# Routing tokens to experts by an inverse list and gathers, with fp32 experts and one joint preparation stage

**Profiler page.** The page is one execution under the profiler, slowest core; times in us unless marked ns, Lnnn a source line. Parts: engine busy times, 40 slices in busy tenths (PEclk is TensorE's granted clock), DMA queues, the critical chain, the costliest instruction groups (busy, mean ns, idle before and its releaser), DMA issues.

```text
span 1238.2 us, 19794 instructions
## 1 busy us (share of the span) xinstructions
PE 1086.1 (88%) x6316; PEld 663.2 (54%) x6317; DVE 698.7 (56%) x1033; ACT 651.0 (53%) x1088; POOL 751.5 (61%) x550
## 2 busy tenths in 40 slices
PE   4132199999979999999999999999999999999981
PEld 3122188888855555555555555555555555555530
DVE  7654144444435666665676666666666666566631
ACT  2152155555545555565566556556656655655631
POOL 2277501111115777678777787876878778788692
PEclk9655599999998999999999999999999999999995
DMA  6055111111110001100101101021010111101101
GB/s 221 4 169 153 47 39 47 51 47 47 47 41 3 24 23 28 35 22 24 39 25 37 41 22 25 22 51 29 23 41 23 28 43 31 25 22 44 37 22 34
DMA packets 62327, 53.61 MB, mean 43 GB/s; under 512 B 11488, under 2 KB 49696, under 8 KB 62256
## 3 DMA queue, kind: packets, MB, share of 16 engines
q1 hardware_dynamic: 48368, 39.55, 11.6%
q0 software_dynamic: 4096, 8.40, 2.3%
q10 hardware_dynamic: 9792, 4.72, 1.2%
HBM read 20.13 MB, written 15.73 MB: 29 GB/s over the span
## 4 chain that ended last, share of the span: by engine, by line
PE 66%; issue 2%; POOL 1%; DVE 1%; ACT 0%; POOLq 0%; DVEq 0%
PE o_ps L361 19%; PE st_ps L340 14%; PE m_ps L350 7%; PE st_ps L344 5%; PE st_ps L420 4%; PE st_ps L427 3%; PE g_ps L398 2%; PE st_ps L320 2%; PE st_ps L328 1%; PE st_ps L330 1%; PE st_ps L329 1%; PE st_ps L322 1%; PE st_ps L321 1%; PE g_ps L322 1%; PE g_ps L320 1%
## 5 line engine op out<-in xcount | busy, mean ns | idle before, releaser
L492 DVE TENSOR_REDUCE nmax<-m_ps 128x2 f32<-128x1024 f32 x256 | 311.3, 1216 | 98.2 <-PE m_ps L350 97.8
L552 POOL TENSOR_TENSOR e_sum<-e_sum,e_sb 128x1024 f32<-128x1024 f32 x128 | 304.4, 2378 | 26.1 <-ACT e_sb L437 16.3
L437 ACT ACTIVATE e_sb<-st_ps 128x1024 f32<-128x1024 f32 x256 | 248.7, 1023 | 132.0 <-PE st_ps L344 131.2
L361 PE MATMUL o_ps<-e_sb,v_sb 128*64 128x512 f32 x1024 | 247.8, 605 | 0.0
L552 POOL TENSOR_TENSOR e_sum<-e_sb 128x1024 f32<-128x1024 f32 x64 | 152.8, 2388 | 47.8 <-ACT e_sb L437 47.0
L566 POOL TENSOR_TENSOR o_sb<-o_sb,r_rows 128x512 f32<-128x512 f32 x64 | 80.6, 1281 | 127.3 <-DMA r_rows<-r_inv 127.2
L498 DVE RECIPROCAL r_inv<-g_ps 128x256 f32<-128x256 f32 x64 | 111.9, 1751 | 54.9 <-PE g_ps L398 54.9
L1166 POOL CAST exp_pick<-block_rows 128x128 fp32r (+1 forms) x72 | 21.0, 293 | 180.2 <-PE exp_y_ps L1108 173.2
L361 PEld LDWEIGHTS o_ps<-e_sb,v_sb 128*64 128x64 f32 x1024 | 62.2, 136 | 114.0 <-issue 74.0
L503 DVE SCALAR_TENSOR_TENSOR q_lo<-st_ps,bias_all,q_hi 128x512 fp32r<-128x512 f32 x64 | 48.1, 751 | 129.3 <-ACT q_hi L468 129.3
L350 PE MATMUL m_ps<-k_hi,q_hi 64*128 64x512 f32 x512 | 117.2, 448 | 4.0 <-DVE nmax L492 2.9
(11 more groups left out here) (215 smaller groups left out, 1902.4 us busy)
## 6 DMA issues: line engine op xcount, KB each, us to landing
r_rows<-r_inv SPq DMA_DIRECT2D x256, 64.0 KB
x_rows<-nrm_zeros SPq DMA_DIRECT2D x8, 576.0 KB, 7.8
exp_x_blk<-x_rows SPq DMA_DIRECT2D x36, 128.0 KB, 2.1
y_rows<-exp_y_blk ACTq DMA_DIRECT2D x36, 128.0 KB, 1.8
wex_w_in<-in_w_v SPq DMA_DIRECT2D x16, 256.0 KB, 3.1
xn_rows<-in_x SPq DMA_DIRECT2D x4, 512.0 KB, 5.7
x_in<-in_x SPq DMA_DIRECT2D x8, 256.0 KB, 3.2
out<-out_sb SPq DMA_DIRECT2D x8, 256.0 KB, 2.6
```

The costliest lines, as they stand in the source:

```text
L361: last = nc.tensor.matmul(o_ps[rows], v_sb[:, p // 4 % 3, kc, c0:c0 + HD], e_sb[:, i % 4, head], start=kc == 0, stop=kc == 3)
L437: nc.scalar.activation(e_sb[:, i % 4], st_ps[:, s % 2 * 2:s % 2 * 2 + 2], ACT.Exp).then_inc(exp_done, 1)
L492: nc.vector.tensor_reduce(nmax[:, p % 2, qt, 0:P:HD], m_ps[:], axis=AX.X, op=ALU.max, negate=True).then_inc(max_done, 1)
L552: nc.gpsimd.tensor_tensor(e_sum[:, p % 4], first, e_sb[:, i % 4], ALU.add).then_inc(e_added, 1)
```

**Starting point.**

| | us |
|---|---|
| median time | 1241.67 |
| time of the profiled execution | 1239.94 |
| span of its trace | 1238.2 |
| PE (TensorE) busy | 1086.1 (88%) |
| DVE (VectorE) busy | 698.7 (56%) |
| ACT (ScalarE) busy | 651.0 (53%) |
| POOL (GpSimd) busy | 751.5 (61%) |

**Computes.**

```python
def _layernorm(x, eps=1e-5):
    return (x - mean(x)) / sqrt(var(x) + eps)

# x: (8, 512, 128) fp32; 16 heads of 64; 8 experts, hidden 512
xn = _layernorm(x)
def attn(x):
    Q, K, V = (x @ W.T + b for W, b in ((Wq, bq), (Wk, bk), (Wv, bv)))  # split by heads
    w = softmax(einsum('bnhd,bmhd->bhnm', Q, K) * (SCALE * adaptive_scale))
    y = x + (einsum('bhnm,bmhd->bnhd', w, V) @ Wo.T + bo)
    return layernorm(y) * gamma + beta
def ffn(x):                               # _wn(v, g): rows of v to length g
    gates = softmax(xf @ _wn(gate_v, gate_g).T + gate_b)
    top_idx = top_k(gates, 2)
    for i in range(8):
        mask = any(top_idx == i)
        h = silu((xf * mask) @ _wn(w1_v[i], w1_g[i]).T + b1[i])
        out += mask * (h @ _wn(w2_v[i], w2_g[i]).T + b2[i])
    return out
result = x + attn(xn) + ffn(xn)
```

**Change tried.** One stage, `prepare`, takes the place of `normalise`, `route` and `prepare_weights`. Counts of earlier tokens come from matmuls. The scatter of rows is gone: for every slot of the sorted list the token's number is computed as a product of one-hot matrices (place within the block by block number, weighted by the token's number), and `experts` gathers rows of `xn_rows` by that list. Weights are all normalised with one scale table. Experts use plain fp32 products with the biases broadcast to all partitions and added by VectorE, and the transposes and fp32r splits for attention are done inside `experts`. The diff, cut to its core (removed code is in the listing above):

```diff
+def prepare(nc, a, t):
...
             @block.sync
...
+                for e in range(E):
+                    sp.dma_start(w1_in[:, e], w1_v[e]).then_inc(w_loaded[e], 16)
+                    sp.dma_start(w2_in[:, e], a["w2_v"][e]).then_inc(w_loaded[e], 16)
...
+                for c in range(CHUNKS):
+                    sp.wait_ge(xn_ready, c + 1)
+                    sp.dma_start(xn_v[c], xn[:, c * CT:(c + 1) * CT]).then_inc(stored, 16)
...
+                sp.dma_start(t.b1[:], a["b1"].rearrange("(o e) n -> o (e n)", o=1).broadcast_to([P, E * FH])).then_inc(broadcast, 16)
...
+                sp.wait_ge(stored, CHUNKS * 16)
+                sp.wait_ge(a_loaded, 4 * 16)
+                sp.wait_ge(broadcast, 4 * 16)
             @block.tensor
...
+                pe.wait_ge(chosen_ready, 1)
+                nc.tensor.matmul(c_ps[:, 0:(TILES + 1) * E], earlier[:], chosen_b[:].rearrange("p t e -> p (t e)"), start=True, stop=False)
+                for i in range(TILES):
+                    last = nc.tensor.matmul(c_ps[:, (i + 1) * E:(TILES + 1) * E], ones[:],
+                                            chosen_b[:, i:i + 1].broadcast_to([P, TILES - i, E]), start=False, stop=i == TILES - 1)
+                last.then_inc(counted, 1)
...
+                for k in range(2):
+                    pe.wait_ge(slots_ready, k + 1)
+                    pe.wait_ge(low_ready, k + 1)
+                    pe.wait_ge(high_ready, k + 1)
+                    for i in range(TILES):
+                        last = nc.tensor.matmul(i_ps[:, 0:2 * BLOCKS], in_slot[:, k, i], token_of[:, k, i].rearrange("p h b -> p (h b)"),
+                                                start=k == 0 and i == 0, stop=k == 1 and i == TILES - 1)
+                last.then_inc(inverted, 1)
             @block.scalar
...
+                for k in range(2):
+                    act.wait_ge(blocks_ready, k + 1)
+                    nc.scalar.activation(token_of[:, k, :, 0], token_of[:, k, :, 1], ACT.Copy, scale=part_no[:]).then_inc(low_ready, 1)
             @block.vector
...
+                for k in range(2):
+                    shape = [P, TILES, BLOCKS]
+                    nc.vector.tensor_tensor(token_of[:, k, :, 1], iota[:, 0:BLOCKS].unsqueeze(1).broadcast_to(shape),
+                                            place[:, 0, k].unsqueeze(2).broadcast_to(shape), ALU.is_equal).then_inc(blocks_ready, 1)
+                for k in range(2):
+                    shape = [P, TILES, P]
+                    nc.vector.tensor_tensor(in_slot[:, k], iota[:].unsqueeze(1).broadcast_to(shape),
+                                            place[:, 1, k].unsqueeze(2).broadcast_to(shape), ALU.is_equal).then_inc(slots_ready, 1)
...
+                dve.wait_ge(inverted, 1)
+                step(nc.vector.tensor_scalar(ids[:], i_ps[:, BLOCKS:2 * BLOCKS], float(P), None, ALU.mult))
+                tt(slot_id[:], i_ps[:, 0:BLOCKS], ids[:], ALU.add)
+                nc.vector.tensor_copy(t.slot_token[:], slot_id[:])
+            @block.gpsimd
...
+                for k in range(2):
+                    pool.wait_ge(low_ready, k + 1)
+                    shape = [P, TILES, BLOCKS]
+                    nc.gpsimd.tensor_tensor(token_of[:, k, :, 1], token_of[:, k, :, 1], iota[:, 0:TILES].unsqueeze(2).broadcast_to(shape), ALU.mult)\
+                        .then_inc(high_ready, 1)
...
+def experts(nc, t):
...
+        def pe_step(pe, it, k):
...
+                nc.tensor.matmul(h_ps[:, s], xT[:, s], t.w1[:, bass.ds(pe_expert[k + 1] * FH, FH)], start=True, stop=True).then_inc(h_done, 1)
...
+                for c in range(HC):
+                    last = nc.tensor.matmul(y_ps[:, 0:D], hT[:, s, c], t.w2[:, bass.ds(w0 + c * D, D)], start=c == 0, stop=c == HC - 1)
+                last.then_inc(y_done, 1)
...
+            if isinstance(it, int) and it == 0 and 0 <= k < 4:
+                for j in (2 * k, 2 * k + 1):
+                    below(pe, a_kept, j)
+                    for i in range(4):
+                        last = nc.tensor.transpose(a_ps[:, i], t.aw_in[:, i, j], t.ident[:])
+                    last.then_inc(aT_done, 1)
...
+        def dve_step(dve, it, k):
...
+                    find(dve, dve_expert, it, k + 1)
+                dve.wait_ge(h_done, b + 2)
+                below(dve, h_ready, b)
+                nc.vector.tensor_tensor(hb[:, s], h_ps[:, s], t.b1[:, bass.ds(dve_expert[k + 1] * FH, FH)], ALU.add).then_inc(h_biased, 1)
...
+        def gather(pool, b):
+            below(pool, xT_done, b - 3)
+            pool.indirect_dma_start(x_blk[:, b % 4], None, t.xn_rows, bass.IndirectOffsetOnAxis(ap=t.slot_token[:, b:b + 1], axis=0))\
+                .then_inc(loaded[b % 4], 16)
+        def casts(pool, n):
...
+                pairs = [(t.xs[:, (2 * b + part) * N:(2 * b + part + 1) * N], t.yacc[:, b * N:b * N + N]) for part in range(2)]
+            (high, src), (low, _) = pairs
+            nc.gpsimd.tensor_copy(high, src).then_inc(cast, 1)
+            pool.wait_ge(cast, 2 * n + 1)
+            nc.gpsimd.tensor_tensor(low, src, high, ALU.subtract).then_inc(cast, 1)
...
+            @block.gpsimd
+            def _(pool):
+                for b in range(4):
+                    gather(pool, b)
+                for b in range(4, BLOCKS):
+                    gather(pool, b)
+                    if b >= 12 and b % 2 == 0 and (b - 12) // 2 < 3 * NPAIR:
+                        casts(pool, (b - 12) // 2)
```

More of the change, by code:

```diff
@@ L85, in normalise @@
[L85 to L92, removed]
+            return ctx.enter_context(nc.semaphore("pre_" + name))
@@ new lines, in prepare @@
+        steps, steps_i = sb("steps", [P, BLOCKS]), sb("steps_i", [P, BLOCKS], I32)
+        over, ids = sb("over", [P, BLOCKS, E]), sb("ids", [P, BLOCKS])
+        blocks = sb("blocks", [P, 3, E])
+        row, pick = sb("row", [P, TILES, E]), sb("pick", [P, TILES, E])
+        sel, place_i, place = sb("sel", [P, 2, TILES]), sb("place_i", [P, 2, 2, TILES], I32), sb("place", [P, 2, 2, TILES])
+        iota_i, iota = sb("iota_i", [P, P], I32), sb("iota", [P, P])
+        part_i, part_no = sb("part_i", [P, 1], I32), sb("part_no", [P, 1])
@@ L110, in _ @@
[L110 to L120, removed]
+                sp.dma_start(rows[0:R_G2, :], a["w1_g"].rearrange("e (c p) -> (e c) p", p=P)).then_inc(once, 16)
@@ new lines, in _ @@
+                sp.dma_start(rows[R_G2:NORMS, :], a["w2_g"]).then_inc(once, 16)
+                w1_v = a["w1_v"].rearrange("e (c p) d -> e p c d", p=P)
+                for e in range(E):
+                    sp.dma_start(w1_in[:, e], w1_v[e]).then_inc(w_loaded[e], 16)
+                    sp.dma_start(w2_in[:, e], a["w2_v"][e]).then_inc(w_loaded[e], 16)
+                for half in range(2):
+                    sp.dma_start(q_scale[half * HD:half * HD + HD, :], a["adaptive_scale"]
+                                 .rearrange("(o r h) -> h o r", h=2, o=1)[half].broadcast_to([HD, NPAIR]),
+                                 allow_slow_non_contiguous=True).then_inc(q_loaded, 16)
@@ L126, in transposes @@
                     for j in (2 * c, 2 * c + 1):
-                        below(pe, x_low, j - 3)
+                        below(pe, x_copied, j - 3)
                         for q in range(QT):
-                            last = nc.tensor.transpose(xT_ps[:, j % 4, q * P:q * P + P], tile(j * QT + q), t.ident[:])
+                            last = nc.tensor.transpose(xw_ps[:, j % 4, q * P:q * P + P], xn[:, j * QT + q], t.ident[:])
                         last.then_inc(xT_done, 1)
                 def logits(c):
+                    pe.wait_ge(gateT_ready, 1)
                     for j in (2 * c, 2 * c + 1):
[L135 to L145, removed]
+                        pe.wait_ge(x_copied, j + 1)
+                        for i in range(j * QT, j * QT + QT):
+                            last = nc.tensor.matmul(l_ps[:, i * E:i * E + E], t.yacc[:, i * P:i * P + P], gateT[:], start=True, stop=True)
+                    last.then_inc(lg_done, 1)
                 pe.wait_ge(gate_ready, 1)
-                nc.tensor.transpose(r_ps[:], gate_in[:], t.ident[:]).then_inc(gateT_done, 1)
+                nc.tensor.transpose(r_ps[:, 0:P], gate_in[:], t.ident[:]).then_inc(gateT_done, 1)
                 transposes(0)
-                pe.wait_ge(gate_ready, 2)
+                pe.wait_ge(once, 2 * 16)
+                nc.tensor.transpose(i_ps[:, 0:P], rows[:], t.ident[:]).then_inc(rowsT, 1)
                 for c in range(1, CHUNKS):
@@ L154, in _ @@
                 logits(CHUNKS - 1)
+                pe.wait_ge(chosen_ready, 1)
[4 more added lines that the diff above has]
+                last.then_inc(counted, 1)
+                pe.wait_ge(x_copied, B)
+                for e in range(E):
+                    pe.wait_ge(w1_scaled, e + 1)
+                    below(pe, w_kept, 2 * e - 3)
+                    for c in range(HC):
```

(247 more changed lines are left out.)

654 lines of the change are left out of this document (120 added, 534 removed).

**Estimate beforehand.** Prediction: attention waits for the experts, and GpSimd's scatters bound the way to them. 1241.7 - 68 (earlier first gather) - 11 (bias product) + 8 (moved transposes) is about 1170, stated as 1168 us, range 1143 to 1194.

**Effect.** The edit saved 4.8% of the run time.

The changed kernel takes 1182.58 us (median of 4 runs, 1182.56 to 1182.59) against 1241.72 before: a ratio of 0.9522, 95% interval 0.9503 to 0.9541, 59.1 us less. Its profiled execution took 1182.57 us with a span of 1180.8.

The account below looks back on a forecast made before the run.

Parts of the forecast that it names:

- The path is GpSimd, 83.4 us of scatters: Between routing's choice and the first expert load: 64 scatters at 1.001 us plus 19.4 us of issue time, removed by the change.
- The prediction's 68 us: Ahead of the experts: first gather at about 82 us against the first expert load at 150.05, 68 us off.
- First gather at about 82 us: End of the new list-building after routing: choice at 47 us, places at 58, then one-hot tables, products and matmuls.
- put at 11.5 us: Building the gather list: GpSimd's two products, 4,608 elements at 2.5 ns, take 11.5 us.
- ScalarE's copy, put at 3 us: Building the one-hot tables before the first gather: ScalarE's copy takes about 3 us, by estimate.
- The transfers were done by then, as forecast: Before the first gather at about 82 us: transfers of some 13 MB should just be done.
- The experts gain 11 and lose 8 us: Experts: dropping the second layer's bias product takes 11 us off; thirty-two attention transposes and their copies add 8.
- the 0.15 us assumed: Each expert block: saving counted for the dropped second-layer bias product, at most 0.28 us; 11 us off in all.
- The 8 us put down for attention's moved transposes: First four expert blocks: thirty-two attention transposes and their copies move in and add 8 us.
- Gathers and casts stay below a block: GpSimd beside the experts: two gathers (2.6 us) per pair, casts (about 2) in 24 pairs, below two blocks' time.
- the forecast's way to slower: Experts: gathers, casts and DVE's register loads make blocks wait, 3.9 us not 2.85, returning 79 us; about 1249 us; slower 0.03.
- Nothing in attention changes: Attention, first product at 355.10 us before: nothing in it is edited, so every microsecond saved ahead comes off the end.

**Why the prediction was right in direction and size, and where its steps missed.**

The prediction was 1168 us in a range of 1143 to 1194; measured were 1182.58. The main cause of the 59 us: two chains of work that ran side by side behind the routing choice, GpSimd's scatters (the experts' first load followed at 150.05 us) and the scaling and transposing of the weights (done at 130.5 us), were both taken off the way to the experts. The first transpose of the experts came at 89.31 us in place of 152.22.

- **"The path is GpSimd, 83.4 us of scatters": wrong.** The prediction took the scatters for the only thing between the choice and the experts and left the weights out. The kernel before without its scatters took 1221.19 us, only 20.4 less. The weights ended at 130.5 us anyway, 20 us before the first load at 150.05, while the scatters ran beside them. The changed kernel with the experts' weights put back behind routing took 1212.29 us, 29.7 more than the changed kernel. The prediction's 68 us came near the 64 between first load and first gather because the change also moved the weights: that was luck. Of the 62.9 us at the first transpose, taking out the scatters accounts for 19.3 (152.22 to 132.93) and doing the experts' weights beside routing for 28.9 (118.23 against 89.31). The other 14.7 were not run apart. Attention's weights are the likely part: in the trace of before their transposes and splits stood from 119.4 to 130.5 us behind the experts' weights, and the change moves them in among the experts.
- **"First gather at about 82 us": 4 us too early.** GpSimd's two products of the token table with the tile number, put at 11.5 us, took 15.5, because VectorE's fills of the other table and these products waited for each other; by the order in which they ended, about half of the 15.5 us was waiting. Without the products the first gather moved from 86.08 to 79.04 us and the time fell by 7.4 us. ScalarE's copy, put at 3 us without a row, took 2.3. The transfers were done by then, as forecast: 246 GB/s from 30 to 60 us, 5 from 60 to 90.
- **"The experts gain 11 and lose 8 us": they lost 4.7 in all.** The own work of a block fell more than the 0.15 us assumed: with no register loads on TensorE a block took 2.54 us before and 2.30 after, 17.3 us for 72. What the sum did not contain is TensorE's register load of the expert's number, from which it works out the address of the weights: 0.3 us and some arithmetic in TensorE's queue, three in two blocks by the program, before and after. With one expert's weights for all blocks, and so without these loads, the kernel before fell by 10.2 us and the changed one by 27.9. From first transpose to attention the experts gained 12.8 us from that edit before (202.88 to 190.12) and 26.6 after (207.58 to 181.01). So the same loads cost 13.8 us more after the change. That the shorter queue of products hides less of them is the likely reason; no run shows it. What is left of the difference is 8.2 us: -17.3 + 13.8 + 8.2 = +4.7. The 8 us put down for attention's moved transposes fit it: the four blocks that carry them took 17.1 us in the run with one expert, where four others took 9.2.
- **"Gathers and casts stay below a block": right.** With all of them running, a block took 2.69 us, and 2.30 once TensorE's register loads were gone. So the forecast's way to slower, 3.9 us a block through gathers, casts and VectorE's register loads, did not come: VectorE's loads ran on beside the 2.30 us. Its price was added up wrongly too: 3.9 in place of 2.85 us over 72 blocks is 76 us, not 79.
- **"Nothing in attention changes": right,** 883.1 to 883.9 us.

Against the forecast the experts took 7.7 us more than expected, the first gather 4.1, its landing 1.1 (3.23 us from gather to transpose, 2.17 from load to transpose before) and attention 0.8, together 13.7. The forecast was also rounded down by 2.7 us from its own sum, and the trace of before, in which these stretches were read, was 1.8 us below the median: 13.7 + 2.7 - 1.8 gives the 14.6 us that were missed.

**What to carry to other kernels.**

Before a long chain is booked as gain, look for the next chain that ends at the same barrier: here the end of the weights, 130.5 us, stood in the trace, and it capped the gain from taking out 83 us of scatters at 20. When an engine's products get fewer, check what else stands in its queue: without TensorE's register loads of the expert the changed kernel was 27.9 us faster. A way to take these loads out of the loop with the right experts, or to place them where they cost less, was not run.

**What the runs showed of the hardware that was not expected.**

VectorE and GpSimd took turns, instruction by instruction, in the changed kernel's stage before the experts, where VectorE fills a table and GpSimd multiplies another. The first fill ran 4.42 us undisturbed from 63.57; the product that GpSimd began at 64.58 ended only at 71.89, about 3.9 us after the fill; the second fill, begun at 67.90, ended at 76.17, 4.3 us after that product; the second product ended at 80.07, and VectorE's compare begun at 76.09 ended at 80.68, 0.6 us later. Without GpSimd's products a fill took 4.42 us and the compare 0.75. The Trainium skill, "SBUF — State Buffer", section "SBUF: two separate sides", says that the port pair the two engines share is an exclusive lock held for a whole instruction; these times agree with it.

A busy share near 100% hid a loss. Among the experts of the kernel before, TensorE counts as busy 164.52 of 165 us, and yet the kernel fell by 10.2 us when its register loads of the expert's number went. In the trace matmul records overlap their successors (in the changed kernel a transpose of 0.27 us was followed by the next product 0.11 us later), so that a short pause can vanish in the sum. The distance from a block to the next shows it: 2.54 us without the loads, 2.73 on average with them (66 blocks from 163.75 to 343.68).
